# Moving the attention output product from the stage boundary into the next attention stage, into another PSUM tile

## The chip, the core and the metric

The kernel runs on one core of one Trainium2 chip. The metric is the device time of one execution, in microseconds. A core has five engines that run their own instruction lists and meet only at semaphores: TensorE (PE in the profile; its weight loads are PEld), VectorE (DVE), ScalarE (ACT), GpSimd (POOL), and SyncE (SP), which issues DMAs. [...]

## The reference

For each of 16 sequences of 256 tokens of width 128, the reference computes, from the layer-normalised input `xn`:

```python
return x + _L0_attn_ref(xn, ...) + _L0_ffn_ref(xn, ...)
```

The first part is a state-space scan: a depthwise convolution over time, step sizes by a sigmoid of a 128x128 product, and for each of 16 states the recurrence `s = exp(dt*A)*s + dt*x*b`, summed with weights `c` to y. The second is attention with a mixture of experts behind it:

```python
h = layernorm(x, ln_g, ln_b)
q, k = l2norm(h @ Wq) * q_scale, l2norm(h @ Wk) * k_scale      # 16 heads of 64
attn = softmax(causal(q @ k.T * 10))
out = (attn @ v) @ Wo                                          # 1024 -> 128
h = layernorm(out, ln_g, ln_b)
gate = softmax(h @ gate_w + gate_b)                            # 8 experts
hid = gelu(h @ w1 + b1)                                        # 128 -> 512 each
moe = sum_e gate[e] * (hid[e] @ w2[e] + b2[e])
return layernorm(moe, ln_g, ln_b)
```

All is float32. The kernel splits some operands into a high and a low float16 part (`hTh`, `hTl`; `w1h`, `w1l`; `QTh`, `QTl`, ...) and sums three products.

## The kernel before, in words

Everything is written by hand: each engine has a function that lists its instructions in order, and every dependency is an explicit wait on a counting semaphore. There is no scheduler. Each engine's list is a prologue, sixteen bodies and a tail (`bodies`, L210). Body i is a software pipeline over four sequences at once:

- **Attention stage**, `for k in range(NP + 2)`, k = 0 to 9. For sequence i and head pair k: `scores` (L381, PSUM tile S2), exponentials on ScalarE (`exps`, L673), causal selection on GpSimd, `weigh` for pair k-1 (L403, PSUM tiles O0 and O1), division on VectorE (`divide`), transposition back for pair k-2 (`turn_o`, L420) and the copy of it to SBUF on ScalarE (`copy_ot`, L678). `weigh(p)` writes the O tile that `copy_ot(p-2)` must have read. Between them stand the projections q, k and v of sequence i+1 (`project`, `project_v`), the square sums of their norms, and 7 of the 16 scan steps of sequence i (`scan`, `add_state`). The inverse roots of the norms go through ScalarE (`norm_qk`, L626; `inverse_root`, a logarithm and an exponential).
- **Expert stage**, `for m in range(NE + 2)`, m = 0 to 9. For sequence i-1: `expert_up` of expert m (PSUM tiles U0 and U1), gelus on ScalarE, `expert_down` of expert m-1, and the weighted sum on VectorE (`add_expert`). Among them, for sequence i+1: transposition of q and k (`turn_qk`, L332, PSUM tiles J0 and J1), high parts on ScalarE (`high`, L639), low parts on VectorE (`low`, L984), and products for the row maxima of the softmax (`scores_for_max`, L348, in S2). The other 9 scan steps stand here too.

`turn_qk(n)` writes tile J0 or J1 in turn, and so waits until `low(n-2)` has read it: `pe.wait_ge(t_lo, s * NL + n - 1)` (L340). `low(n)` in turn waits for `high(n)` (L987). ScalarE needs two function tables: one with exponential and logarithm in the attention stage, one with gelu and tanh in the expert stage. It loads them once per stage (`with_exp_and_ln`, L604; `with_gelu_and_tanh`, L607).

After the attention of sequence i, `output(i)` (L426) multiplies by Wo: 2 token tiles times 8 products of 128x128 in float32, 16 products in all. It runs at m = 0 of the same body, between `turn_qk` 0, 1 and `turn_qk` 2, 3, and writes S2. `copy_output` (L663) on ScalarE takes the result to `z2`, and `scores_for_max(i+1, 0)` waits for that copy, since it writes S2 as well (L353). The layer norm of the result is spread over VectorE as numbered steps (`o_step`, L1020; table `O_AT`, L1217): steps 0 and 1, the statistics, at m = 9, the rest in the next body's attention stage, from k = 1 to k = 8. It is chained with `root_o` (ScalarE, k = 0), `turn_z2` (TensorE, k = 3), `gate_logits` (TensorE, k = 5), and `gate_exps` (ScalarE, k = 7). `turn_y` and `add_y` add the scan's result to the residual, at k = 0 and k = 4. The first expert's `expert_up` ends the attention stage (k = 9).

"The boundary" below is the stretch from the last `turn_o` of an attention stage to `gated_b2` (L466), which is ready when VectorE has copied the transposed gate (`gateT`, L1066) at the end of a run of scan steps, `low` 0 to 3 and small steps.

## Time and profile before

| | |
|---|---|
| median of 3 runs | 1245.36 us (1244.53 to 1245.54) |
| profiled execution | 1244.53 us, span 1242.8 us |
| mean granted TensorE clock | 0.969 |
| TensorE busy | 1120.8 us, 90% of the span |
| VectorE busy | 1023.1 us, 82% |
| ScalarE busy | 796.3 us, 64% |
| GpSimd busy | 248.3 us, 20% |
| one body in the steady state (608.44 to 680.63 us) | 72.19 us |

The busy shares are means over the whole span. The timelines, below, show each engine's instructions in order of time; a value in brackets at the end of a row is the idle time of that engine just before it and the instruction that ended it. Matmuls overlap: a row's duration is that of the instructions from the first one's start to the last one's end, while the next group starts earlier. So the time that a group takes on TensorE is read from start to start.

### The profile page before, as it was taken

The numbers are of one execution on the slowest core, as the hardware profiler recorded it, in microseconds if no ns is written. First come the engines' busy times: TensorE is split into PE (matmuls) and PEld (weight loads), VectorE is DVE, ScalarE is ACT, GpSimd is POOL, SyncE is SP. The second block draws the span as 40 slices with busy tenths as digits, with TensorE's granted clock in tenths as the row PEclk, the third lists the DMA queues.
The fourth block names the chain that finished last, engine by engine and source line by source line (L and its number), as shares of the span: only waits on it lengthen the run. The fifth ranks groups of instructions, "written<-read, shape, count | busy, mean of one in ns | idle before, by whom it ended". The sixth has DMA issues, their size and how long they took to land.

```text
span 1242.8 us, 27742 instructions
## 1 busy us (share of the span) xinstructions
PE 1120.8 (90%) x10435; PEld 920.9 (74%) x10435; DVE 1023.1 (82%) x2710; ACT 796.3 (64%) x1868; POOL 248.3 (20%) x283
## 2 busy tenths in 40 slices
PE   4586899999999999999999999999999999999967
PEld 1364678787877878787787878778787878878867
DVE  6769689898888989888898988889898888988652
ACT  5284766758576675858667585866758585675634
POOL 1231130402113040211303021121302122130100
PEclk9596899999999999999999999999999999999989
DMA  6001000000000000000000000000000000000000
GB/s 190 5 1 43 2 1 15 2 10 6 10 6 1 15 1 10 6 10 6 1 15 1 10 6 10 6 1 14 1 11 5 10 6 6 6 6 2 5 5 5
DMA packets 18723, 14.61 MB, mean 12 GB/s; under 512 B 2408, under 2 KB 16160, under 8 KB 18592
## 3 DMA queue, kind: packets, MB, share of 16 engines
q1 hardware_dynamic: 17680, 12.76, 3.5%
q8 instruction: 84, 1.38, 0.5%
q14 instruction: 47, 0.39, 0.1%
q10 hardware_dynamic: 912, 0.09, 0.1%
HBM read 10.75 MB, written 2.10 MB: 10 GB/s over the span
## 4 chain that ended last, share of the span: by engine, by line
PE 57%; DVE 18%; ACT 17%; issue 7%; DMA 1%; SPq 0%; DVEq 0%
PE O L500 19%; PE O L416 7%; DVE st L1108 5%; PE S L399 4%; ACT P L676 4%; PE U L484 4%; PE U L485 4%; PE U L486 4%; PE S L363 3%; ACT aexp L688 3%; PE S L359 2%; PE J L344 2%; ACT raw L622 2%; ACT sq L624 2%; DVE KTl L995 2%
## 5 line engine op out<-in xcount | busy, mean ns | idle before, releaser
L703 ACT ACTIVATE hid<-U,b1c 128x256 f32<-128x256 f32 x512 | 200.7, 474 | 190.3 <-PE U L486 190.1
L500 PE MATMUL O<-w2s,hid 128*128 128x128 f32 x2048 | 251.5, 276 | 0.0
L500 PEld LDWEIGHTS O<-w2s,hid 128*128 128x128 f32 x2048 | 238.5, 192 | 2.9
L827 POOL TENSOR_SCALAR_AFFINE_SELECT P<-P 128x512 f32<-128x512 f32 x128 | 82.5, 645 | 767.7 <-ACT P L676 767.7
L416 PE MATMUL O<-Vx,P 128*128 128x66 f32 x1536 | 197.5, 278 | 19.5 <-ACT OT L682 19.4
L416 PEld LDWEIGHTS O<-Vx,P 128*128 128x128 f32 x1536 | 181.0, 191 | 35.7 <-issue 26.1
L1108 DVE TENSOR_TENSOR_SCAN st<-aexp,u 128x256 f32<-128x256 f32 x256 | 203.9, 797 | 2.7 <-ACT aexp L688 2.7
L819 POOL TENSOR_TENSOR raw<-raw,nr 128x512 f32<-128x512 f32 x128 | 151.3, 1210 | 146.9 <-DVE nr L981 120.3
L1118 DVE SCALAR_TENSOR_TENSOR y<-st,bc,y 128x256 f32<-128x256 f32 x240 | 143.0, 596 | 8.3 <-issue 0.2
L1079 DVE SCALAR_TENSOR_TENSOR acc<-O,gate,acc 128x128 f32<-128x128 f32 x256 | 77.9, 346 | 87.2 <-PE O L500 85.2
L484 PE MATMUL U<-h2h,w1h 128*128 128x256 f16 x512 | 140.6, 275 | 0.0
L485 PE MATMUL U<-h2l,w1h 128*128 128x256 f16 x512 | 140.6, 275 | 0.0
L486 PE MATMUL U<-h2h,w1l 128*128 128x256 f16 x512 | 140.5, 274 | 0.0
L1007 DVE TENSOR_REDUCE mxn<-S 128x2 f32<-128x256 f32 (+1 forms) x256 | 129.9, 549 | 5.8 <-PE S L363 5.7
L676 ACT ACTIVATE P<-S 128x768 f32<-128x768 f32 x128 | 103.6, 809 | 21.8 <-PE S L399 21.4
L688 ACT ACTIVATE aexp<-dt,negA 128x256 f32<-128x256 f32 x256 | 116.6, 513 | 0.0
L682 ACT ACTIVATE OT<-O 128x256 f32<-128x256 f32 x128 | 48.8, 381 | 67.7 <-PE O L423 67.4
L962 DVE TENSOR_REDUCE ssq<-sq 128x8 f32<-128x512 f32 x128 | 86.6, 677 | 5.9 <-ACT sq L624 5.9
L309 PE MATMUL J<-wh,hTh 128*128 128x512 f16 x192 | 74.3, 387 | 16.2 <-ACT Vx L636 14.5
L344 PE MATMUL J<-ident,raw 128*128 128x128 f32 x512 | 72.0, 287 | 8.9 <-POOL raw L819 4.8
L622 ACT ACTIVATE raw<-J 128x512 f32<-128x512 f32 x128 | 76.5, 597 | 2.9 <-PE J L311 2.7
L624 ACT ACTIVATE sq<-J 128x512 f32<-128x512 f32 x128 | 78.0, 609 | 0.0
(162 smaller groups left out, 2031.2 us busy)
## 6 DMA issues: line engine op xcount, KB each, us to landing
xin<-in_L_attn_x SPq DMA_DIRECT2D x16, 128.0 KB, 2.2
xres<-in_L_attn_x SPq DMA_DIRECT2D x16, 128.0 KB, 2.4
hid<-in_L_ffn_w SPq DMA_DIRECT2D x2, 1024.0 KB, 6.0
out_dram<-fin SPq DMA_DIRECT2D x16, 128.0 KB, 1.8
raw<-in_L_ffn_Wq SPq DMA_DIRECT2D x1, 512.0 KB, 4.5
raw<-in_L_ffn_Wk SPq DMA_DIRECT2D x1, 512.0 KB, 6.5
raw<-in_L_ffn_Wv SPq DMA_DIRECT2D x1, 512.0 KB, 7.4
wos<-in_L_ffn_Wo SPq DMA_DIRECT2D x1, 512.0 KB, 11.0
```

Of the source, the lines that this page charges most:

```text
L416: last = mm(dst, P32[:, p % 3, a, c0:c0 + P], Vx[:, kb, 2 * p + a, :], start=(kb == 0), stop=(kb == t))
L484: mm(dst, w1h[:, f:f + P], h2h[:, :], start=True, stop=False)
L485: mm(dst, w1h[:, f:f + P], h2l[:, :], start=False, stop=False)
L486: last = mm(dst, w1l[:, f:f + P], h2h[:, :], start=False, stop=True)
L500: last = mm(O[e % 2][:, t * P:(t + 1) * P], hid[:, e % 2, m, t * P:(t + 1) * P], w2s[:, e * FC + m, :], start=(m == 0), stop=(m == FC - 1))
L676: fn(P32[:, p % 3, :, 0:SEQ + P], S2[:, :, 0:SEQ + P], ACT.Exp).then_inc(ex_done, 1)
L688: fn(aexp[:, d, :], dt[:, :], ACT.Exp, scale=negA[:, d:d + 1]).then_inc(a_done, 1)
L703: fn(hid[:, e % 2, f % FC, :], U[q % 2][:, m * SEQ:(m + 1) * SEQ], ACT.Gelu_apprx_tanh, bias=b1c[:, f:f + 1], scale=1.0 / WS).then_inc(gel ...
L819: nc.gpsimd.tensor_tensor(group, group, nr[:, j * 8:(j + 1) * 8].unsqueeze(2).broadcast_to([P, 8, DH]), ALU.mult).then_inc(unit, 1)
L1007: V.tensor_reduce(mxn[:, t, g, hh:hh + DH + 2:DH + 1], S2[:, :, t * P:(2 * t + 1) * P], AX.X, ALU.max, negate=True).then_inc(mx_done, 1)
L1108: V.tensor_tensor_scan(st[:, d % 2, :], aexp[:, d, :], u[:, :], 0.0, ALU.mult, ALU.add).then_inc(scan_done, 1)
L1118: V.scalar_tensor_tensor(y[:, s % 2, :], st[:, d % 2, :], bc[:, d:d + 1], y[:, s % 2, :], ALU.mult, ALU.add).then_inc(y_done, 1)
```

## The change

- `output` is split by token tile, and the two halves go to the next body's attention stage, k = 0 and k = 1. They write U0 instead of S2; the wait of `scores_for_max` on the copy goes.
- `turn_y` moves from k = 0 to k = 3 and writes U0; `turn_z2` from k = 3 to k = 6; `gate_logits` from k = 5 to k = 7.
- ScalarE: `copy_output` moves to k = 2 of the next body, `root_o` from k = 0 to k = 4, `gate_exps` from k = 7 to k = 9. `copy_v(2)` goes ahead of the last `copy_ot`. `high` 0 and 1 go from ahead of the gelu table load to behind the first expert's four gelus.
- VectorE: `o_step` 0 and 1 go to k = 3, 2 to 5 to k = 5, 6 to 8 to k = 7, 9 to 11 to k = 8, 12 and 13 to m = 0. Two scan steps are one k earlier. `add_y` goes to k = 5. `low` 0 and 1 go behind scan step 7, instead of into it.
- The tail gets both halves of the last `output`.

The diff (`expert_up(i-1, 0)` keeps its place in the order: the end of the k loop is the beginning of the m loop):

```diff
--- before.py
+++ after.py
@@ -350,7 +350,6 @@
                 pe.wait_ge(t_hi, s * NL + 2 * (p // 2) + 2)
                 if p == 0:
                     from_one(pe, ex_done, s * NP)
-                    from_one(pe, wo_copied, s)
                 else:
                     pe.wait_ge(mx_done, s * 2 * NP + 2 * p)
                 for t in range(T):
@@ -423,33 +422,33 @@
                     last = tr(O[p % 2][:, t * P:(t + 1) * P], On[:, p % 2, t, :], ident[:, :])
                 last.then_inc(ot_ready, 1)
 
-            def output(s):
-
-                pe.wait_ge(ot_done, (s + 1) * NP)
-                pe.wait_ge(ex_done, (s + 1) * NP)
-                for t in range(T):
-                    for m in range(HD // P):
-                        last = mm(S2[:, 0, t * P:(t + 1) * P], OT[:, m, t * P:(t + 1) * P],
-                                  wos[:, m, :], start=(m == 0), stop=(m == HD // P - 1))
-                last.then_inc(wo_ready, 1)
+            def output(s, t, before):
+                if t == 0:
+                    pe.wait_ge(ot_done, (s + 1) * NP)
+                    if before:
+                        pe.wait_ge(gelu_done, s * NE * FC)
+                for m in range(HD // P):
+                    last = mm(U[0][:, t * P:(t + 1) * P], OT[:, m, t * P:(t + 1) * P],
+                              wos[:, m, :], start=(m == 0), stop=(m == HD // P - 1))
+                if t == T - 1:
+                    last.then_inc(wo_ready, 1)
 
             def turn_y(s):
                 pe.wait_ge(y_done, (s + 1) * DS)
-                from_one(pe, gelu_done, s * NE * FC)
-                for t in range(T):
-                    last = tr(U[1][:, t * P:(t + 1) * P], y[:, s % 2, t * P:(t + 1) * P], ident[:, :])
+                pe.wait_ge(wo_copied, s + 1)
+                for t in range(T):
+                    last = tr(U[0][:, t * P:(t + 1) * P], y[:, s % 2, t * P:(t + 1) * P], ident[:, :])
                 last.then_inc(y_tr, 1)
 
             def turn_z2(s):
                 pe.wait_ge(o_vec, s * KO + 10)
-                from_one(pe, gelu_done, s * NE * FC)
+                pe.wait_ge(xy_done, s + 1)
                 for t in range(T):
                     last = tr(U[0][:, t * P:(t + 1) * P], z2[:, t, :], ident[:, :])
                 last.then_inc(o_tr, 1)
 
             def gate_logits(s):
                 pe.wait_ge(o_vec, s * KO + 11)
-                pe.wait_ge(xy_done, s + 1)
                 for t in range(T):
                     last = mm(U[1][:, t * NE:(t + 1) * NE], h2T[:, t * P:(t + 1) * P], gws[:, :],
                               start=True, stop=True)
@@ -545,22 +544,22 @@
                     if new and k >= NP:
                         project_v(i + 1, 2 * (k - NP))
                         project_v(i + 1, 2 * (k - NP) + 1)
-                    if old and k == 0:
+                    if old and k < T:
+                        output(i - 1, k, older)
+                    if old and k == 3:
                         turn_y(i - 1)
-                    if old and k == 3:
+                    if old and k == 6:
                         turn_z2(i - 1)
-                    if old and k == 5:
+                    if old and k == 7:
                         gate_logits(i - 1)
                     if k >= 2:
                         turn_o(i, k - 2)
-                    if old and k == 9:
+                for m in range(NE + 2):
+                    if old and m == 0:
                         expert_up(i - 1, 0)
-                for m in range(NE + 2):
                     if new and m in TURN_AT:
                         turn_qk(i + 1, TURN_AT[m])
                         turn_qk(i + 1, TURN_AT[m] + 1)
-                    if m == 0:
-                        output(i)
                     if old and m == 1:
                         turn_gate(i - 1, (i + 1) * NP)
                     if new:
@@ -582,6 +581,8 @@
                         pe.wait_ge(w1_low, 2)
 
             def tail():
+                output(LAST, 0, True)
+                output(LAST, 1, True)
                 turn_y(LAST)
                 turn_z2(LAST)
                 gate_logits(LAST)
@@ -662,8 +663,7 @@
 
             def copy_output(s):
                 act.wait_ge(wo_ready, s + 1)
-                from_one(act, o_tr, s)
-                fn(z2[:, :, :].rearrange("p t d -> p (t d)"), S2[:, 0, 0:SEQ], ACT.Copy).then_inc(wo_copied, 1)
+                fn(z2[:, :, :].rearrange("p t d -> p (t d)"), U[0][:, 0:SEQ], ACT.Copy).then_inc(wo_copied, 1)
 
             def gate_exps(s):
                 act.wait_ge(o_vec, s * KO + 17)
@@ -747,6 +747,8 @@
                 for k in range(NP + 2):
                     if k >= 3:
                         copy_ot(i, k - 3)
+                    if old and k == 2:
+                        copy_output(i - 1)
                     if k < NP:
                         exps(i, k)
                     if k == 0:
@@ -755,7 +757,7 @@
                         copy_raw(i + 1, k - 1)
                     if older and k == 0:
                         last_norm(i - 2)
-                    if old and k == 0:
+                    if old and k == 4:
                         root_o(i - 1)
                     if newer and k == 5:
                         norm(i + 2)
@@ -767,24 +769,21 @@
                     if new and k == 9:
                         copy_v(i + 1, 0)
                         copy_v(i + 1, 1)
-                    if old and k == 7:
+                    if old and k == 9:
                         gate_exps(i - 1)
+                if new:
+                    copy_v(i + 1, 2)
                 copy_ot(i, NP - 1)
                 if new:
-                    copy_v(i + 1, 2)
                     copy_v(i + 1, 3)
                     norm_qk(i + 1, 1)
-                    high(i + 1, 0)
-                    high(i + 1, 1)
                 with_gelu_and_tanh()
                 for m in range(NE + 2):
                     if not old and m in (2, 6):
                         split_w1(m // 4)
                     if old and m == 0:
                         gelus(i - 1, m)
-                    if m == 0:
-                        copy_output(i)
-                    if new and m > 0 and m in TURN_AT:
+                    if new and m in TURN_AT:
                         high(i + 1, TURN_AT[m])
                         high(i + 1, TURN_AT[m] + 1)
                     if old and 1 <= m < NE:
@@ -797,6 +796,7 @@
 
             def tail():
                 last_norm(LAST - 1)
+                copy_output(LAST)
                 root_o(LAST)
                 gate_exps(LAST)
                 with_gelu_and_tanh()
@@ -1145,7 +1145,7 @@
                 dve.wait_ge(xb_done, s + 1)
                 dve.wait_ge(y_tr, s + 1)
                 from_one(dve, e_vec, s * KE)
-                V.tensor_tensor(xy[:, :, :].rearrange("p t d -> p (t d)"), U[1][:, 0:SEQ],
+                V.tensor_tensor(xy[:, :, :].rearrange("p t d -> p (t d)"), U[0][:, 0:SEQ],
                                 xb[:, :, :].rearrange("p t d -> p (t d)"), ALU.add).then_inc(xy_done, 1)
 
             def prologue():
@@ -1214,8 +1214,8 @@
 
             E_AT = {0: (0, 1), 1: (2, 3, 4), 2: (5, 6), 3: (7,)}
             G_AT = {0: (0, 1), 4: (2,), 8: (3, 4, 5)}
-            O_AT = {1: (2,), 2: (3, 4, 5), 4: (6, 7), 5: (8,), 6: (9, 10, 11), 8: (12, 13)}
-            SCAN_AT = {1: 0, 3: 1, 5: 2, 6: 3, 7: 4, 8: 5, 9: 6}
+            O_AT = {3: (0, 1), 5: (2, 3, 4, 5), 7: (6, 7, 8), 8: (9, 10, 11)}
+            SCAN_AT = {1: 0, 2: 1, 4: 2, 6: 3, 7: 4, 8: 5, 9: 6}
 
             def body(i, older, old, new, newer):
                 for k in range(NP + 2):
@@ -1234,7 +1234,7 @@
                     if older:
                         for n in E_AT.get(k, ()):
                             e_step(i - 2, n)
-                    if old and k == 4:
+                    if old and k == 5:
                         add_y(i - 1)
                     if old:
                         for n in O_AT.get(k, ()):
@@ -1246,6 +1246,9 @@
                         scan(i, SCAN_AT[k])
                         add_state(i, SCAN_AT[k])
                 for m in range(NE + 2):
+                    if old and m == 0:
+                        o_step(i - 1, 12)
+                        o_step(i - 1, 13)
                     if old and m == 2:
                         o_step(i - 1, 15)
                     if old and m >= 2:
@@ -1253,13 +1256,11 @@
                     if m < NE + 1:
                         scan(i, m + 7)
                         if new and m == 0:
-                            low(i + 1, 0)
-                            low(i + 1, 1)
                             norm_step(i + 1, 1, 1)
                             norm_step(i + 1, 1, 2)
                             norm_step(i + 1, 1, 3)
                         add_state(i, m + 7)
-                    if new and m > 0 and m in TURN_AT:
+                    if new and m in TURN_AT:
                         low(i + 1, TURN_AT[m])
                         low(i + 1, TURN_AT[m] + 1)
                     if old and m == 1:
@@ -1284,15 +1285,12 @@
                     if new and m == 9:
                         step_inputs(i + 1, 0)
                         step_inputs(i + 1, 1)
-                    if m == 9:
-                        o_step(i, 0)
-                        o_step(i, 1)
 
             def tail():
                 for n in range(8):
                     e_step(LAST - 1, n)
                 add_y(LAST)
-                for n in range(2, 16):
+                for n in range(16):
                     o_step(LAST, n)
                 for e in range(NE):
                     add_expert(LAST, e)
```

TensorE at the boundary (bodies 1 to 14), before: `turn_qk` is L344, `output` is L432, `turn_gate` is L463. J0 and J1 are the PSUM tiles of `turn_qk`.

```order
L486 MATMUL U1<-h2h,w1l 128x256
L344 MATMUL J0<-ident,raw 128x128 [waits v_done,unit]
L344 MATMUL J0<-ident,raw 128x128 x3
L344 MATMUL J1<-ident,raw 128x128 [waits v_done,unit]
L344 MATMUL J1<-ident,raw 128x128 x3
L432 MATMUL S2<-wos,OT 128x128 [waits ex_done,ot_done]
L432 MATMUL S2<-wos,OT 128x128 x15
L344 MATMUL J0<-ident,raw 128x128 [waits t_lo,unit]
L344 MATMUL J0<-ident,raw 128x128 x3
L344 MATMUL J1<-ident,raw 128x128 [waits t_lo,unit]
L344 MATMUL J1<-ident,raw 128x128 x3
L463 MATMUL O1<-ident,gate 128x128 [waits ot_done,o_vec]
```

And of the changed kernel:

```order
L485 MATMUL U1<-h2h,w1l 128x256
L344 MATMUL J0<-ident,raw 128x128 [waits v_done,unit]
L344 MATMUL J0<-ident,raw 128x128 x3
L344 MATMUL J1<-ident,raw 128x128 [waits v_done,unit]
L344 MATMUL J1<-ident,raw 128x128 x3
L344 MATMUL J0<-ident,raw 128x128 [waits t_lo,unit]
L344 MATMUL J0<-ident,raw 128x128 x3
L344 MATMUL J1<-ident,raw 128x128 [waits t_lo,unit]
L344 MATMUL J1<-ident,raw 128x128 x3
L462 MATMUL O1<-ident,gate 128x128 [waits ot_done,o_vec]
```

The sixteen products of L432 have left; the second pair of L344, which waits on `t_lo`, now stands directly behind the first.

ScalarE at the same place, before. L636 is `copy_v`, L612 and L614 are `norm_qk`, L645 to L649 are `high` 0 and 1 and then 2 and 3, L703 the gelus, L666 `copy_output`.

```order
L612 ACTIVATE nln<-ssq,eps_l2 128x32
L614 ACTIVATE ny<-nln 128x32
L645 ACTIVATE QTh<-J0,wcol 128x256
L646 ACTIVATE QTh<-J0,wcol 128x256
L649 ACTIVATE KTh<-J1 128x512
L608 ACT_TABLE_LOAD
L703 ACTIVATE hid<-U0,b1c 128x256 x2
L703 ACTIVATE hid<-U1,b1c 128x256 x2
L666 ACTIVATE z2<-S2 128x256
L645 ACTIVATE QTh<-J0,wcol 128x256
L646 ACTIVATE QTh<-J0,wcol 128x256
```

And of the changed kernel (L646 to L650 are `high`, L609 is the table load):

```order
L613 ACTIVATE nln<-ssq,eps_l2 128x32
L615 ACTIVATE ny<-nln 128x32
L609 ACT_TABLE_LOAD
L703 ACTIVATE hid<-U0,b1c 128x256 x2
L703 ACTIVATE hid<-U1,b1c 128x256 x2
L646 ACTIVATE QTh<-J0,wcol 128x256
L647 ACTIVATE QTh<-J0,wcol 128x256
L650 ACTIVATE KTh<-J1 128x512
```

The table load and the four gelus now stand ahead of `high` 0 and 1.

VectorE from k = 6 to k = 7, before: L981 is the last step of the norms of q and k, L1045 to L1054 are `o_step` 9 to 11, L1108 and L1118 a scan step, L1013 and L1016 `divide`.

```order
L981 SCALAR_TENSOR_TENSOR nr<-nw,ny 128x32
L1045 TENSOR_TENSOR gl<-U1,gbrow 128x16
L1050 TENSOR_REDUCE gm<-gl 128x2
L1054 TENSOR_SCALAR gl<-gl,gm 128x8 x2
L1108 SCALAR_TENSOR_TENSOR st<-aexp,u 128x256
L1118 SCALAR_TENSOR_TENSOR y<-st,bc,y 128x256
L1013 RECIPROCAL rr<-O1 128x4
L1016 TENSOR_TENSOR On<-O1,rr 128x256
L962 TENSOR_REDUCE ssq<-sq 128x8
L1108 SCALAR_TENSOR_TENSOR st<-aexp,u 128x256
```

And of the changed kernel (L1035 to L1042 are `o_step` 6 to 8):

```order
L981 SCALAR_TENSOR_TENSOR nr<-nw,ny 128x32
L1108 SCALAR_TENSOR_TENSOR st<-aexp,u 128x256
L1118 SCALAR_TENSOR_TENSOR y<-st,bc,y 128x256
L1013 RECIPROCAL rr<-O1 128x4
L1016 TENSOR_TENSOR On<-O1,rr 128x256
L962 TENSOR_REDUCE ssq<-sq 128x8
L1035 TENSOR_SCALAR h2T<-U0,cols 128x256
L1039 CAST h2h<-h2T 128x256
L1042 TENSOR_TENSOR h2l<-h2T,h2h 128x256
L1108 SCALAR_TENSOR_TENSOR st<-aexp,u 128x256
```

`o_step` 9 to 11 have left k = 6, and 6 to 8 have come to k = 7, ahead of its scan step; 9 to 11 follow at k = 8.

## Rows read from the trace of the kernel before

**Rows 1.** The page: busy time of each engine, and the clock slices.

```profile
PE 1120.8 (90%) x10435; PEld 920.9 (74%) x10435; DVE 1023.1 (82%) x2710; ACT 796.3 (64%) x1868; POOL 248.3 (20%) x283
...
PEclk9596899999999999999999999999999999999989
```

**Rows 2.** Timeline of TensorE, start of body 8's attention stage (start us, us).

```profile
640.20 0.38 PE L440 MATMUL U<-ident,y 128*128 128x128 f32 x2
...
640.54 0.28 PE L399 MATMUL S<-mT,sel 64*128 64x256 bf16 x2
...
643.44 0.28 PE L399 MATMUL S<-mT,sel 64*128 64x256 bf16 x2
...
647.73 1.52 PE L416 MATMUL O<-Vx,P 128*128 128x66 f32 x12 [0.34 <-ACT OT L682]
```

**Rows 3.** Timeline of TensorE, end of that attention stage.

```profile
656.19 0.51 PE L454 MATMUL U<-gws,h2T 128*128 128x8 f32 x4
...
661.24 1.52 PE L416 MATMUL O<-Vx,P 128*128 128x66 f32 x12 [0.39 <-ACT OT L682]
...
670.14 0.44 PE L423 MATMUL O<-ident,On 128*128 128x128 f32 x2 [0.29 <-DVE On L1016]
```

**Rows 4.** Timeline of ScalarE, the first step of that attention stage.

```profile
641.09 0.28 ACT L612 ACTIVATE oln<-omv,eps_ln 128x2 f32<-128x2 f32 x1
...
641.51 0.89 ACT L688 ACTIVATE aexp<-dt,negA 128x256 f32<-128x256 f32 x2
```

**Rows 5.** Timeline of VectorE in that attention stage.

```profile
652.09 0.72 DVE L1039 CAST h2h<-h2T 128x256 f16<-128x256 f32 x1
...
654.21 0.42 DVE L1042 TENSOR_TENSOR h2l<-h2T,h2h 128x256 f16<-128x256 f32 x1
...
660.06 0.19 DVE L974 SCALAR_TENSOR_TENSOR nu<-ny,nve 128x32 f32<-128x32 f32 x1 [2.87 <-ACT ny L614]
...
661.03 0.36 DVE L1054 TENSOR_SCALAR gl<-gl,gm 128x8 f32<-128x8 f32 x2
...
667.59 0.36 DVE L1062 TENSOR_SCALAR gate<-ge,grs 128x8 f32<-128x8 f32 x2
```

**Rows 6.** Timeline of TensorE across the boundary of the two stages.

```profile
671.73 1.04 PE L344 MATMUL J<-ident,raw 128*128 128x128 f32 x8
...
672.60 3.74 PE L432 MATMUL S<-wos,OT 128*128 128x128 f32 x32
...
676.17 1.04 PE L344 MATMUL J<-ident,raw 128*128 128x128 f32 x8
...
679.99 0.71 PE L469 MATMUL O<-b2s,gateT 8*128 8x128 f32 x4 [0.65 <-DVE gateT L1066]
```

**Rows 7.** Timeline of ScalarE across the same boundary.

```profile
672.37 0.47 ACT L645 ACTIVATE QTh<-J,wcol 128x256 f16<-128x256 f32 x1
...
673.71 1.28 ACT L608 ACT_TABLE_LOAD   x1
...
675.00 1.57 ACT L703 ACTIVATE hid<-U,b1c 128x256 f32<-128x256 f32 x4
...
676.44 0.40 ACT L666 ACTIVATE z<-S 128x256 f32<-128x256 f32 x1
```

**Rows 8.** Timeline of VectorE across the same boundary.

```profile
673.24 0.48 DVE L990 SCALAR_TENSOR_TENSOR QTl<-J,wcol,QTh 128x256 f16<-128x256 f32 x1 [0.63 <-ACT QTh L646]
...
674.63 0.18 DVE L974 SCALAR_TENSOR_TENSOR nu<-ny,nve 128x32 f32<-128x32 f32 x1
...
675.57 1.53 DVE L1108 TENSOR_TENSOR_SCAN st<-aexp,u 128x256 f32<-128x256 f32 x1
...
679.53 0.41 DVE L1066 COPY gateT<-O 128x256 f32<-128x256 f32 x1
```

**Rows 9.** Timeline of TensorE in body 0.

```profile
105.01 0.50 PE L359 MATMUL S<-KTh,QTh 64*128 64x128 f16 x4 [2.85 <-DVE mxn L1007]
```

**Rows 10.** Stretches in body 0: us, busy time by engine, PEclk, DMA.

```profile
104.00:106.00 2.00, 0.99 (x9) 0.71 (x10) 1.97 (x4) 0.29 (x1) 1.13 (x2) 0.57 0.00 0
```

## The prediction

> **What bounds the kernel now.** I read the page first, then the timelines of one steady body (body 8) engine by engine, last the stretches with the clock. TensorE is busy 90% of the span, and its clock is full in every slice of the steady state [rows 1]. So the steady body of 72.19 us is nearly all TensorE work, and the question is where the few gaps are. At the start of the attention stage there is almost none: step k = 1 starts at 640.54 directly behind the y transposes of 640.20, the next at 643.44; the first visible wait is the 0.34 us at 647.73, where the weighing waits for ScalarE's copy of O [rows 2]. At its end there are more: 0.39 us before 661.24 for the same reason, and 0.29 us before the last `turn_o` at 670.14, for VectorE's division [rows 3].
>
> The boundary is another matter. From `turn_o` at 670.14 to `gated_b2` at 679.99 it takes 9.85 us, and ends in a wait of 0.65 us for `gateT` on VectorE [rows 3, 6]. VectorE itself has no gap there after its 0.63 us wait for ScalarE's first `high` at 673.24 until `gateT` at 679.53 [rows 8]. So the boundary is set by the chain ScalarE `high`, VectorE `low` and what is queued behind it. The Wo product, 3.57 us from 672.60 to 676.17 [rows 6], fills time in which TensorE would otherwise stand: it costs next to nothing where it is.
>
> **The change, part by part.**
>
> The output product at its new place. TensorE does the same 16 products: 3.57 us by start to start [rows 6]. In k = 0 and 1 they stand where there is nearly no gap to fill. They cover the wait before 640.54 (at most 0.12 us, since the two transposes before it take some 0.2 of the 0.34 us) and give ScalarE time to catch up, which closes the gap at 647.73: 0.34 us of idle and the drain before it, 0.5 us in all [rows 2]. So 3.57 - 0.1 - 0.5 = about 3.0 us longer. The least that I can defend is 3.57 less all visible waits of the stage (0.1, 0.5, 0.5 at 661.24, 0.4 at 670.14), about 2.1; the most 3.57.
>
> `copy_output` at k = 2 stands ahead of `exps(2)`. What waits behind it on ScalarE needs `scores(2)`, which TensorE issues after the product anyway: nothing. The wait of `turn_y` on it at k = 3 is met long before: nothing.
>
> `root_o` moves to k = 4 on ScalarE. It takes 0.42 us (641.09 to 641.51 [rows 4]). At its old place at k = 0 it cost nobody. At k = 4 it stands ahead of the copy of O that the next weighing waits for. The nearest row is that of 661.24: there `norm_qk`, a pair of the same kind, stands in the same relation and makes TensorE idle 0.39 us [rows 3]. So +0.35, between 0 and 0.5.
>
> VectorE at the end of the stage. At 660.06 it resumes after 2.87 us of waiting for ScalarE [rows 5]; whatever is moved ahead of that point is free. From there its list runs without a gap to the last division, for which TensorE waits at 670.14. Behind that point come `o_step` 6 to 8 (`h2h` 0.72, `h2l` 0.42 [rows 5], `h2T` estimated as between them, and a little overlap: 1.5 us). Out go steps 12 and 13 (0.36 and a reciprocal, 0.46 together [rows 5]). Steps 9 to 11 (the last of them at 661.03 [rows 5]) only go from k = 6 to k = 8. That is +1.0 on the chain. Against it, `turn_z2` and `gate_logits` (some 0.2 and, at 656.19, at most 0.51 [rows 3]), 0.6 us in all, leave the part of TensorE's list that leads to 660.06, so the chain starts that much earlier; and an `add_state` moves out from under GpSimd's work on `raw`, an estimated 0.2. Net +0.2, between 0 and +1.
>
> Attention stage: 3.0 + 0.35 + 0.2 = +3.5 us a body (rounded down).
>
> The boundary. ScalarE now does one `copy_v` less behind the last `copy_ot`, so the norms end, and the table load starts, at 671.9 instead of `high` at 672.37 [rows 7]. Then the load (673.71 to 675.00, 1.29), the four gelus (675.00 to 676.44, 1.44), and `high` 0. From the first `high` to the `low` behind it takes 0.87 (672.37 to 673.24 [rows 7, 8]). So `low(0)` starts at 671.9 + 1.29 + 1.44 + 0.87 = 675.5, 2.3 us later than now. It takes two instructions, 0.9 us to the signal [rows 8]. The second pair of transpositions, which needs it, starts at 676.45: the product in front of it is gone, and yet it starts no earlier than the 676.17 of before [rows 6]. Behind that wait stand `turn_gate`, `scores_for_max(0)` and `expert_up(1)`; no engine gains. VectorE takes 6.29 us from `low(0)` to `gateT` now (673.24 to 679.53). The norm steps and one `add_state`, 0.94 us from 674.63 to 675.57 [rows 8], go ahead of `low(0)`, into its wait, and up to 0.6 more comes back where a scan step now escapes GpSimd (the scan at 675.57 takes 1.53 beside it). That leaves 4.75 to 5.35; with 4.85, `gateT` is at 680.35 and `gated_b2` at 680.8, against 679.99. So +0.8, between 0 (if the waits overlap better) and +1.4. The gain of the removed product is nil: what is late next is `low(0)`.
>
> The clock. TensorE then idles from 672.6 to 676.45, 3.85 us, in every one of these bodies. In body 0 an idle of 2.85 us before 105.01 [rows 9] is followed by a mean granted clock of 0.57 in the stretch 104 to 106 [rows 10], so most of it was at 1.2 GHz of 2.4. I expect the same here. TensorE's work from the second pair of transpositions to `gated_b2` is some 3.0 us (676.17 to 679.99 less the wait [rows 6]) at full clock and 6.0 at half. From 676.45 that ends at 679.5 at full clock, with 1.3 us to spare before `gateT`, and at 682.5 at half, 1.7 late. The clock will come back on the way, so I take 0.7, between 0 and 1.7 plus what the first expert loses.
>
> The Trainium skill, page "TensorE: Matmul & The Clock Gate", section "HAM oscillation — how this bites in real kernels", has the rule that bursts of matmuls with waits between them begin cold each time, and that the loss is the throttled time times one half. By it all 14 boundaries would pay; if this held for all 6 us of such work, the formula would give 3 us each, of which the 1.3 us to spare hides a part. No steady boundary of the trace has so long an idle, so the rows neither show nor exclude it there.
>
> The ends. Body 15 gains at its boundary, where no `high` or `low` exists, up to the product's 3.57 us, and loses about as much in its attention stage. The tail's product runs beside VectorE's last norm steps, and the statistics behind it add a microsecond. Body 0 has no gelus between load and `high`. I take 0, within 4 us either way.
>
> **The sum.** 3.5 + 0.8 + 0.7 = 5.0 us in each of bodies 1 to 14: 70 us. The profiled execution took 1244.53 us, so 1314.5; the median of the runs is 0.8 above it: 1315.
>
> **The rivals.**
>
> *The clock holds.* Then 4.3 us a body, 60 us: 1305. For it: the clock is full in all steady slices [rows 1]. Against it: the row of 105.01.
>
> *The attention stage absorbs what it can, and the boundary stays as long as it is.* 2.1 to 2.6 us a body, 36 us at the upper value: 1281. For it: the boundary ends on VectorE in either kernel. Against it: later `high`, and more VectorE work behind 660.06.
>
> *TensorE sets the boundary* (the other side). If `low(0)` were not what is waited for, the boundary would lose the product and the 0.65 us wait, 4.2 us, against +3.5 in the attention stage: -0.7 a body, 10 us: 1235, faster. It decides from the point where `low(0)` is done before the first pair of transpositions ends, at 672.6. Even in the present order `low(0)` only starts at 673.24 [rows 8], so little speaks for it.
>
> *The freeing of S2 does it, or nothing does.* `scores_for_max(0)` no longer waits for the copy. The trace shows no such wait to be won: it starts behind other work. Time as before: 1245.
>
> *The clock stays low into the experts.* The first expert's eight and twelve products then cost their time again, 3.5 us more a body: 1364.
>
> **Chances.** The forecast 0.55, its own range 1302 to 1330; the clock holds 0.2; the cheap variant 0.12; TensorE sets the boundary 0.06; nothing 0.02; the clock stays low 0.05. The range must leave out no more than 2 in 10: from 1281, where the cheap variant stands, to 1338, which is 6.6 us a body (the upper bounds of boundary or clock, not both). What a measurement can tell from no change is about 0.2% here. Faster 0.06, within it 0.02, slower 0.92.
>
> **What the changed profile would show.** The body's period goes to 76.5 to 77.5 us. TensorE: the two halves of the product at the start of the attention stage with no wait that is won, an idle of 3 to 4 us at the second pair of L344, released by VectorE's `low` (L990 or L992), and a clock below full behind it. ScalarE: table load, gelus, then `high`, with `high` waiting for nobody. VectorE: a wait of 1 us or more for `QTh` in place of 0.63. The prediction is wrong if that idle at the second pair is under 1 us, if the attention stage grows by less than 2 us, or if the clock stays full.

## The result: slower by 7.3%

The changed kernel takes 1336.22 us (median of 4 runs, 1334.99 to 1337.26), the kernel before 1245.35 us beside it. The ratio is 1.0731, with a 95% interval of 1.0712 to 1.0749. The prediction was 1315, with a range of 1281 to 1338. So the time lies in the range, near its upper end, and above the 1302 to 1330 that the prediction named as the forecast's own: 91 us more where 70 were forecast.

The page of the changed kernel, same parts as in [rows 1], then the chain's shares and one group of part 5:

```profile
span 1335.2 us, 27712 instructions
...
PE 1166.4 (87%) x10435; PEld 948.6 (71%) x10435; DVE 1017.0 (76%) x2710; ACT 807.9 (61%) x1868; POOL 243.2 (18%) x283
...
PEclk9595999899999989989899998989999898999889
...
PE 69%; ACT 13%; DVE 12%; issue 5%; POOL 0%; SPq 0%; DMA 0%; DVEq 0%; POOLq 0%; ACTq 0%
...
L344 PE MATMUL J<-ident,raw 128*128 128x128 f32 x512 | 82.7, 313 | 65.3 <-DVE QTl L992 59.9
```

TensorE issues as many instructions as before (x10435) and is busy longer, with a lower busy share. Its clock is no longer full in every steady slice, and the mean granted clock is 0.931 instead of 0.969. The group L344, the transpositions of q and k, has got 65.3 us of idle in front of it, 59.9 of them released by VectorE's `low` (L992). In the kernel before that idle was 8.9 us.

To see where the time went I cut each body in three by TensorE's starts: the attention stage from the second transposition of maxima (`turn_max(1)`: L377 before, L376 now) to the last `turn_o`, the boundary from there to `gated_b2`, the experts from there to the next body's `turn_max(1)`. The means are over bodies 2 to 13, and the period is the mean of these bodies.

| us | attention | boundary | period |
|---|---|---|---|
| before | 30.87 | 9.93 | 72.28 |
| changed | 35.21 | 11.83 | 78.53 |
| difference | +4.34 | +1.90 | +6.25 |

The mean of the boundary before holds one odd body: it takes 9.83 to 9.85 us in every body but the third, which takes 10.87 (more on it at the end). The experts take 31.48 us in either kernel. From the same starts, bodies 1 to 14 together grew by 88.2 us (before, they stand between 131.81 and 1143.73 us; now between 133.73 and 1233.83), what lies before them by 1.9, and what lies behind them by 2.4: together the growth of the span.

TensorE of the changed kernel in body 8 (start us, us, ..., idle before):

```profile
685.89 1.95 PE L431 MATMUL U<-wos,OT 128*128 128x128 f32 x16
687.77 0.28 PE L398 MATMUL S<-mT,sel 64*128 64x256 bf16 x2
...
690.57 1.95 PE L431 MATMUL U<-wos,OT 128*128 128x128 f32 x16
...
703.19 1.52 PE L415 MATMUL O<-Vx,P 128*128 128x66 f32 x12 [0.34 <-ACT OT L682]
...
720.15 0.44 PE L422 MATMUL O<-ident,On 128*128 128x128 f32 x2 [0.54 <-DVE On L1016]
...
721.74 1.04 PE L344 MATMUL J<-ident,raw 128*128 128x128 f32 x8
726.63 1.23 PE L344 MATMUL J<-ident,raw 128*128 128x128 f32 x8 [3.86 <-DVE QTl L992]
...
731.48 0.71 PE L468 MATMUL O<-b2s,gateT 8*128 8x128 f32 x4
```

The halves of the Wo product (L431) stand at 685.89 and 690.57. The next step starts 1.88 us behind the first, and the second is as long: the full price. The wait for ScalarE's copy that [rows 2] has before the weighing of k = 3 is gone; instead one of 0.34 us stands at 703.19, in k = 5, behind `root_o`. The last `turn_o` waits 0.54 us at 720.15 [rows 3 has 0.29]. Then the two pairs of L344: in [rows 6] the product filled the time between them, here TensorE idles 3.86 us.

ScalarE in the same stretch:

```profile
721.99 1.28 ACT L609 ACT_TABLE_LOAD   x1
723.28 1.57 ACT L703 ACTIVATE hid<-U,b1c 128x256 f32<-128x256 f32 x4
724.72 0.49 ACT L646 ACTIVATE QTh<-J,wcol 128x256 f16<-128x256 f32 x1
```

The table load, the four gelus, and only then `high` 0: in [rows 7] `high` 0 came first. VectorE:

```profile
712.07 0.32 DVE L1039 CAST h2h<-h2T 128x256 f16<-128x256 f32 x1
712.42 1.15 DVE L1042 TENSOR_TENSOR h2l<-h2T,h2h 128x256 f16<-128x256 f32 x1
...
725.61 0.48 DVE L990 SCALAR_TENSOR_TENSOR QTl<-J,wcol,QTh 128x256 f16<-128x256 f32 x1 [1.59 <-ACT QTh L647]
...
730.58 0.41 DVE L1066 COPY gateT<-O 128x256 f32<-128x256 f32 x1
```

`low(0)` starts at 725.61 after 1.59 us of waiting [rows 8: 0.63], and `gateT` is at 730.58. The row of 712.42 is `h2l`: 1.15 us where [rows 5] has 0.42. It runs while GpSimd multiplies `raw`:

```profile
711.20 4.66 POOL L819 TENSOR_TENSOR raw<-raw,nr 128x512 f32<-128x512 f32 x4
```

And the clock across the boundary (us, busy time by engine, PEclk, DMA):

```profile
725.00:728.00 3.00, 1.37 (x10) 1.06 (x10) 2.39 (x4) 1.77 (x5) 3.00 (x4) 1.00 0.01 3
728.00:731.00 3.00, 3.00 (x20) 2.12 (x20) 2.96 (x7) 1.31 (x4) 0.99 (x1) 0.52 0.00 0
```

The granted clock was still full from 725 to 728, and in the three microseconds from 728 it was at half for nearly all the time (0.52). In body 8 that is late enough to cost little: from 720.15 to 731.48 the boundary takes 11.33 us. So it is in bodies 1, 4, 8 and 11 (11.27 to 11.33). In the other ten of the fourteen the clock had fallen before the second pair of L344, which then takes 1.94 instead of 1.23 us, and the boundary lasts some 12 us. The rows of body 9 show it:

```profile
804.69 1.94 PE L344 MATMUL J<-ident,raw 128*128 128x128 f32 x8 [3.86 <-DVE QTl L992]
...
810.32 0.71 PE L468 MATMUL O<-b2s,gateT 8*128 8x128 f32 x4
```

### The profile page after: what moved, and what is told of

The parts are those of the page before. It is cut to its first block, busy times and chain, and to the rows that moved or that the text cites. A ratio compares the mean times of both kernels' runs of the same rounds, so it can differ in the third digit from the quotient of the medians.

```text
span 1335.2 us, 27712 instructions
## 1 busy us (share of the span) xinstructions
PE 1166.4 (87%) x10435; PEld 948.6 (71%) x10435; DVE 1017.0 (76%) x2710; ACT 807.9 (61%) x1868; POOL 243.2 (18%) x283
## 4 chain that ended last, share of the span: by engine, by line
PE 69%; ACT 13%; DVE 12%; issue 5%; POOL 0%; SPq 0%; DMA 0%; DVEq 0%; POOLq 0%; ACTq 0%
PE O L499 17%; PE O L415 8%; PE S L398 6%; PE U L431 4%; PE U L483 4%; PE U L484 4%; PE U L485 4%; PE J L344 4%; PE S L362 3%; DVE st L1108 3%; PE S L358 3%; PE J L309 2%; ACT P L676 2%; PE J L311 2%; PE J L310 2%
## 5 line engine op out<-in xcount | busy, mean ns | idle before, releaser
L703 ACT ACTIVATE hid<-U,b1c 128x256 f32<-128x256 f32 x512 | 202.3, 473 | 203.1 <-PE U L485 202.4
L1108 DVE TENSOR_TENSOR_SCAN st<-aexp,u 128x256 f32<-128x256 f32 x256 | 199.3, 778 | 4.8 <-ACT aexp L688 4.8
L819 POOL TENSOR_TENSOR raw<-raw,nr 128x512 f32<-128x512 f32 x128 | 141.4, 1133 | 141.1 <-DVE nr L981 114.7
L483 PE MATMUL U<-h2h,w1h 128*128 128x256 f16 x512 | 148.7, 290 | 0.2 <-ACT hid L703 0.2
L484 PE MATMUL U<-h2l,w1h 128*128 128x256 f16 x512 | 148.2, 289 | 0.0
L485 PE MATMUL U<-h2h,w1l 128*128 128x256 f16 x512 | 147.5, 288 | 0.0
L344 PE MATMUL J<-ident,raw 128*128 128x128 f32 x512 | 82.7, 313 | 65.3 <-DVE QTl L992 59.9
L1118 DVE SCALAR_TENSOR_TENSOR y<-st,bc,y 128x256 f32<-128x256 f32 x240 | 129.9, 541 | 8.0
L344 PEld LDWEIGHTS J<-ident,raw 128*128 128x128 f32 x512 | 68.7, 162 | 70.8 <-POOL raw L819 65.8
L1013 DVE RECIPROCAL rr<-O 128x4 f32<-128x4 f32 x128 | 22.9, 179 | 81.9 <-PE O L415 81.9
```

The costliest lines, as they stand in the source:

```text
L344: last = tr(J[n % 2][:, (a * T + t) * P:(a * T + t + 1) * P], raw[:, chunk(t, kind, half), c0:c0 + P], ident[:, :])
L483: mm(dst, w1h[:, f:f + P], h2h[:, :], start=True, stop=False)
L484: mm(dst, w1h[:, f:f + P], h2l[:, :], start=False, stop=False)
L485: last = mm(dst, w1l[:, f:f + P], h2h[:, :], start=False, stop=True)
L703: fn(hid[:, e % 2, f % FC, :], U[q % 2][:, m * SEQ:(m + 1) * SEQ], ACT.Gelu_apprx_tanh, bias=b1c[:, f:f + 1], scale=1.0 / WS).then_inc(gel ...
L819: nc.gpsimd.tensor_tensor(group, group, nr[:, j * 8:(j + 1) * 8].unsqueeze(2).broadcast_to([P, 8, DH]), ALU.mult).then_inc(unit, 1)
```

## The experiments

Two theories stood against each other. Mine: the product was hidden at the boundary, which VectorE and ScalarE set, and is not hidden in the attention stage; the boundary got longer by the later `high` and by the clock. The rival: the boundary was a TensorE stretch, and the loss comes from the moved small steps. Each kernel was timed beside the kernel before, whose median differed a little from time to time (1245.4 to 1247.9 us). So the table gives the ratio to the kernel before beside it, and where the text gives a gain in two numbers, the lower is the difference of the medians and the higher that of the ratios. The stage lengths are means over bodies 2 to 13 of one execution, as above.

| kernel | us | ratio to before (95%) | attention | boundary | period |
|---|---|---|---|---|---|
| before, thin product | 1247.29 | 1.0002 (0.9989 to 1.0014) | 30.89 | 9.99 | 72.62 |
| changed, thin product | 1283.44 | 1.0288 (1.0269 to 1.0307) | 32.12 | 11.44 | 75.04 |
| changed, high first | 1301.10 | 1.0429 (1.0410 to 1.0447) | 35.21 | 9.35 | 76.05 |
| changed, filler | 1322.58 | 1.0600 (1.0577 to 1.0622) | 35.30 | 10.84 | 77.62 |
| changed, h2l late | 1332.28 | 1.0684 (1.0666 to 1.0701) | 34.80 | 12.20 | 78.52 |
| changed, high first, h2l late | 1287.17 | 1.0322 (1.0305 to 1.0338) | 34.34 | 9.33 | 75.15 |
| changed, h2l late, filler | 1311.29 | 1.0526 (1.0511 to 1.0542) | 34.44 | 10.84 | 76.76 |
| changed, high first, h2l late, gateT early | 1286.07 | 1.0326 (1.0307 to 1.0344) | 34.34 | 9.30 | 75.12 |
| before, gateT early | 1236.60 | 0.9917 (0.9902 to 0.9931) | 30.87 | 9.15 | 71.50 |
| before, gateT early, copies and experts early | 1218.72 | 0.9769 (0.9752 to 0.9785) | 30.88 | 7.89 | 70.26 |

### The product's price at its old and at its new place

The same edit in both kernels, one of eight products per token tile:

```diff
-                    for m in range(HD // P):
+                    for m in range(1):
```

In the kernel before:

> The kernel before, with the Wo product cut from 16 products to 2 (one of eight per token tile; the rest of the sum is left out), at its old place at the boundary. It takes 3.1 us of TensorE work out of each body. Theory (the product was hidden there, VectorE's low and gateT chain ends the boundary): the boundary stays at 9.85 us in bodies 1 to 14, only body 15 gains up to 3.1: 1241 to 1245 us. Rival (TensorE's work sets the boundary too): 15 times 3.1 less, about 1199 us.

It measured 1247.29 us, a ratio of 1.0002, and so just above the 1241 to 1245 that the theory gave: taking away seven eighths of the product brings nothing. TensorE at the boundary of body 8:

```profile
676.04 0.61 PE L432 MATMUL S<-wos,OT 128*128 128x128 f32 x4
677.70 1.22 PE L344 MATMUL J<-ident,raw 128*128 128x128 f32 x8 [1.05 <-DVE QTl L992]
...
680.44 0.34 PE L359 MATMUL S<-KTh,QTh 64*128 64x128 f16 x4 [1.29 <-ACT z L666]
...
683.43 0.71 PE L469 MATMUL O<-b2s,gateT 8*128 8x128 f32 x4 [1.02 <-DVE gateT L1066]
```

TensorE now waits 1.05 us for `low(0)`, 1.29 us for ScalarE's copy of the product, and 1.02 us for `gateT`; `gated_b2` stands 9.84 us behind `turn_o`, within 0.01 us of the kernel before [rows 3, 6]. The rival falls. So it is in eleven of the fourteen bodies. In bodies 4 and 9 the boundary got longer (10.08 and 10.34 us); in body 9 the granted clock is 0.65 and 0.50 in the two stretches of two microseconds behind the waits. Body 3 keeps the 10.85 us that it has in the kernel before too, but there the clock fell behind the wait for `gateT` and stayed low into the experts, which took 34.62 instead of 31.48 us:

```profile
318.00:322.00 4.00, 3.00 (x13) 2.77 (x14) 2.30 (x6) 0.00 (x0) 0.82 (x2) 0.64 0.00 0
322.00:326.00 4.00, 4.00 (x24) 3.10 (x24) 2.07 (x6) 0.00 (x0) 0.00 (x0) 0.51 0.00 0
```

The ratio of 1.0002 is itself a sum: body 15, whose boundary has no `low` in it, gained 2.2 us (7.68 to 5.45), and the low clock cost 3.9 in bodies 3, 4 and 9. The proof is in the eleven boundaries that stayed as they were.

In the changed kernel:

> The changed kernel with the same cut: 2 of the 16 products, at the new place, k = 0 and 1 of the attention stage. Theory (nothing hides the product there, bar the ScalarE waits that come back): 2.5 to 3.1 us less in each of 15 bodies, 1290 to 1299 us. Rival (the attention stage grew because of the moved VectorE and ScalarE steps, the product fills waits): less than 1 us a body, above 1321 us.

It measured 1283.44 us, 53 to 55 us below the changed kernel (0.044 in the ratio). That is a bigger gain than either theory gave. The attention stage fell from 35.21 to 32.12 us, 3.09 of the 3.12 us that were taken out (seven eighths of 3.57): nothing came back as a wait. This theory holds, and my lower end of 2.5 was too low. In the 15 attention stages that carry a product that makes 46 us; the boundary's mean also fell by 0.4 in each of 14 bodies, another 5, since the clock fell later: the second pair of transpositions took 1.94 us in three bodies instead of ten, and the boundary is 11.33 to 11.35 us in eleven. TensorE in body 8:

```profile
660.56 0.38 PE L431 MATMUL U<-wos,OT 128*128 128x128 f32 x2
660.90 0.28 PE L398 MATMUL S<-mT,sel 64*128 64x256 bf16 x2
```

A half now takes 0.34 us to the next start.

### high ahead of the table load

```diff
                     norm_qk(i + 1, 1)
+                    high(i + 1, 0)
+                    high(i + 1, 1)
                 with_gelu_and_tanh()
...
-                    if new and m in TURN_AT:
+                    if new and m > 0 and m in TURN_AT:
                         high(i + 1, TURN_AT[m])
```

> The changed kernel with ScalarE's high 0 and 1 back ahead of the table load; all else as changed. Theory (the second pair of transpositions waits for low(0), which waits for high(0) behind load and gelus): TensorE's idle there falls from 3.86 us to about 2, the boundary from 12 to about 9.6 us: 2.3 us a body over 14 bodies, about 1304 us. Rival (the boundary is long because of the moved gate steps on VectorE, or the clock alone): 1325 us or more.

It measured 1301.10 us, 35 to 38 us less (0.030 in the ratio), against 32 expected. The boundary lasts 9.35 us in the mean, less than the kernel before's, and 9.20 where the clock stays full. So all of the boundary's growth hangs on where `high` stands, the clock's part included. TensorE, body 8:

```profile
706.69 1.94 PE L344 MATMUL J<-ident,raw 128*128 128x128 f32 x8 [2.18 <-POOL raw L821]
...
711.30 0.71 PE L468 MATMUL O<-b2s,gateT 8*128 8x128 f32 x4
```

The idle is down from 3.86 to 2.18 us. The row names GpSimd as its end, but the count of GpSimd's multiplications that this transposition waits for is the one that the first pair needed already; it waits for `low(0)` too, whose last part starts at 706.07 and takes 0.47. The clock still falls, in eight boundaries of fourteen: this pair took 1.94 us.

### Filling the idle: what the clock costs

```diff
                         turn_qk(i + 1, TURN_AT[m] + 1)
+                    if old and new and m == 0:
+                        pe.wait_ge(ex_done, (i + 1) * NP)
+                        for n in range(16):
+                            mm(S2[:, 0, 0:P], ident[:, :], wos[:, n % 8, :], start=True, stop=True)
```

> The changed kernel with 16 products of 128x128 in float32 added behind the first pair of transpositions in bodies 1 to 14, whose result nobody reads: 3.57 us of TensorE work into its idle of 3.86 us. Theory (the idle lowers the clock, the matmuls after it pay): the clock stays full, gated_b2 waits for gateT, the boundary falls from 11.3 to 12.1 us to about 10.9: 1320 to 1325 us, faster with more work. Rival (the clock costs nothing, since VectorE ends the boundary): 1336 us, or more by the part of the filler that does not fit.

It measured 1322.58 us: 14 to 16 us faster (0.0131 in the ratio) for 3.57 us of useless work a body. TensorE and then its clock, body 8:

```profile
714.47 3.74 PE L566 MATMUL S<-wos,ident 128*128 128x128 f32 x32
718.50 1.22 PE L344 MATMUL J<-ident,raw 128*128 128x128 f32 x8 [0.29 <-DVE QTl L996]
...
722.91 0.71 PE L468 MATMUL O<-b2s,gateT 8*128 8x128 f32 x4 [1.06 <-DVE gateT L1070]
```

```profile
718.00:719.00 1.00, 0.71 (x6) 0.43 (x5) 1.00 (x3) 0.00 (x0) 1.00 (x2) 1.00 0.00 0
720.00:721.00 1.00, 1.00 (x14) 0.80 (x11) 0.96 (x2) 0.49 (x2) 0.86 (x1) 1.00 0.00 0
```

The filler (L566) closes the idle to 0.29 us, the clock stays full, and `gated_b2` waits 1.06 us for `gateT`. From 712.01 to 722.91 the boundary takes 10.90 us, and 10.89 to 10.90 in ten of the fourteen bodies. So the boundary's growth splits in two: 1.0 us from the later `low(0)` (10.89 less 9.85), and 0.9 us from the clock (the mean of 11.83 less 10.89). In the other four, bodies 2, 6, 10 and 14, the clock fell inside the attention stage, which took 36.2 us in bodies 6 and 14, and their boundaries are shorter (10.51 to 10.77). The longest wait of TensorE in the ten microseconds before such a fall, in body 6, is 0.57 us.

### h2l beside GpSimd

```diff
-            O_AT = {3: (0, 1), 5: (2, 3, 4, 5), 7: (6, 7, 8), 8: (9, 10, 11)}
+            O_AT = {3: (0, 1), 5: (2, 3, 4, 5), 7: (6, 7), 8: (8, 9, 10, 11)}
```

> The changed kernel with one VectorE step, o_step 8 (h2l), moved from k = 7 to k = 8, out from beside GpSimd's four multiplications on raw. In the changed kernel it took 1.15 us there against 0.42 in the kernel before. Theory (the end of the attention stage is VectorE's chain, and h2l waits for GpSimd's instruction): the last turn_o comes 0.7 us earlier in 14 bodies, about 1326 us. Rival (TensorE's and ScalarE's chain of copies ends the stage, h2l only fills slack): 1336 us.

It measured 1332.28 us, 4 to 6 us less (0.0047 in the ratio): between the two. The trace shows why. In the even bodies the attention stage went from some 35.2 to 34.34 us, as the theory says, with `h2l` back at its length, first row below. In the odd ones it stayed at 35.2 to 35.3, since the clock was at half in part of the stage, as in these two microseconds of body 9:

```profile
715.67 0.42 DVE L1042 TENSOR_TENSOR h2l<-h2T,h2h 128x256 f16<-128x256 f32 x1
```

```profile
793.00:794.00 1.00, 1.00 (x4) 0.40 (x3) 1.00 (x3) 0.00 (x0) 0.69 (x1) 0.50 0.00 0
794.00:795.00 1.00, 1.00 (x4) 0.41 (x3) 0.93 (x6) 0.00 (x0) 0.00 (x0) 0.50 0.00 0
```

And what the even bodies won in this stage they lost behind it: their boundary took 12.31 us, with its second pair of transpositions at half clock. So the period of bodies 2 to 13 is 78.52 us, where the changed kernel has 78.53, and 2.0 of the 3.3 us by which the span got shorter came in body 14.

To tell the step from the clock, the same edit was run with the filler:

> The changed kernel with h2l at k = 8 and with the filler of 16 products behind the first pair of transpositions. The first alone won only 4 us: its trace shows attention stages of 34.34 us, as expected, beside others of 35.27 us in which the clock was at 0.50 for some 3 us. Theory (the clock ate the rest of the gain, and falls less with the filler): attention stage 34.34 us and boundary 10.9 us in nearly all bodies, 14 times 0.85 less than the filler alone (1322.6): about 1311 us. Rival (h2l is worth 4 us whatever the clock does): 1318 us.

1311.29 us, as the theory has it: 34.35 us of attention and 10.90 of boundary in nearly all bodies. So `h2l` beside GpSimd costs some 0.85 us a body (35.19 in most bodies of the filler alone, less 34.35), and in the run without filler the clock had eaten all of it in bodies 2 to 13. The clock still fell once, in body 9's attention stage (35.36 us), with no wait above 0.56 us in the nine microseconds before; what brings that about stays open.

### Both, and the gate's copy

> The changed kernel with both: high 0 and 1 ahead of the table load, and o_step 8 at k = 8. Theory: the two gains add up, 1336 less 32 less 10, about 1294 us; what is left over the kernel before is the product in the attention stage. Rival: the one hides the other, no better than the better of the two alone.

1287.17 us: 49 to 51 us below the changed kernel (0.0409 in the ratio), where the two alone gave 35 to 38 and 4 to 6. Together they give more than the sum, since the attention stage now is 34.34 us in each of bodies 2 to 13. What is left over the kernel before is 3.47 us in the attention stage, of which seven eighths of the product make 3.09 by the thin run; the rest is its last eighth and the other moved steps. The boundary is 0.6 us shorter than before.

The last step was to use the chain that the study had shown. VectorE's copy `gateT` (`o_step` 14) is what `gated_b2` waits for, and `low` 2 and 3 stand ahead of it though nobody needs them for long:

```diff
                 for m in range(NE + 2):
...
+                    if old and m == 1:
+                        o_step(i - 1, 14)
                     if new and m > 0 and m in TURN_AT:
                         low(i + 1, TURN_AT[m])
                         low(i + 1, TURN_AT[m] + 1)
-                    if old and m == 1:
-                        o_step(i - 1, 14)
```

In the kernel before:

> The kernel before with one swap on VectorE: at m = 1 the copy gateT stands ahead of low 2 and 3 instead of behind them. Theory (gated_b2 waits for gateT at the end of VectorE's chain): the wait of 0.65 us before gated_b2 goes, 14 bodies gain 0.6 to 0.8 us each, 1234 to 1237 us. Rival (another wait, the gelus or low, takes its place): 1245 us.

1236.60 us, faster by 0.8%. The boundary is 9.13 us in nearly every body, 0.72 less. TensorE's row of `gated_b2` has no wait any more:

```profile
676.56 0.71 PE L469 MATMUL O<-b2s,gateT 8*128 8x128 f32 x4
```

So from here on TensorE's own list ends the boundary, and the product, which is part of it, is no longer hidden in full. How much of it could be won in this kernel was not measured.

In the improved changed kernel the same swap did not help:

> The changed kernel with high 0 and 1 ahead of the table load, h2l at k = 8, and gateT ahead of low 2 and 3 on VectorE, the swap that was worth 0.72 us a body in the kernel before. Theory (with high early, the boundary ends on VectorE's chain here too, 9.2 to 9.5 us, and TensorE's own work there leaves room): 0.7 to 1.0 us a body less than without the swap (1287.2), 1273 to 1277 us. Rival (TensorE, without the product, already waits elsewhere, for low(0), and that wait is unchanged): 1285 us or more.

1286.07 us, a ratio that can't be told from 1.0322. The rival's number, but not its reason. Two consecutive bodies, 8 and 9, TensorE and its clock:

```profile
698.70 1.94 PE L344 MATMUL J<-ident,raw 128*128 128x128 f32 x8 [2.18 <-POOL raw L821]
...
703.38 0.71 PE L468 MATMUL O<-b2s,gateT 8*128 8x128 f32 x4
```

```profile
774.00 1.23 PE L344 MATMUL J<-ident,raw 128*128 128x128 f32 x8 [2.18 <-POOL raw L821]
...
777.28 0.71 PE L468 MATMUL O<-b2s,gateT 8*128 8x128 f32 x4
```

```profile
699.00:701.00 2.00, 2.00 (x12) 1.67 (x10) 1.97 (x3) 2.00 (x7) 2.00 (x2) 0.50 0.00 0
774.00:776.00 2.00, 2.00 (x20) 1.49 (x21) 1.97 (x3) 1.99 (x7) 2.00 (x2) 1.00 0.00 0
```

The wait of 2.18 us is the same in both. In body 9 the clock stays full and the boundary takes 8.08 us, against 9.20 at full clock without the swap: the swap works. In body 8 the clock is at half, the transpositions take 1.94 us, TensorE's own work ends last, and the boundary takes 9.48 us. Only bodies 4 and 9 are of the fast kind; in the other twelve the clock falls and the boundary takes 9.47 to 9.65 us. The swap wins only where the clock lets it, and the clock fell more often than in the kernel without the swap, where behind the same idle it held in six bodies of fourteen. Why it holds in one body and not in the next stays open.

### A version that beats both

The kernel before with the swap and three moves at the end of the attention stage: `copy_v` 0 and 1 ahead of the copy of O for pair 6, `copy_v` 2 and 3 ahead of that for pair 7, and the first `expert_up` ahead of the last `turn_o`.

```diff
 # ScalarE
                 for k in range(NP + 2):
+                    if new and k == 9:
+                        copy_v(i + 1, 0)
+                        copy_v(i + 1, 1)
                     if k >= 3:
                         copy_ot(i, k - 3)
...
+                if new:
+                    copy_v(i + 1, 2)
+                    copy_v(i + 1, 3)
                 copy_ot(i, NP - 1)
 # TensorE
+                    if old and k == 9:
+                        expert_up(i - 1, 0)
                     if k >= 2:
                         turn_o(i, k - 2)
-                    if old and k == 9:
-                        expert_up(i - 1, 0)
```

(The lines at their old places are removed, and the swap is in it as above.)

> The kernel before with that swap, and at the end of the attention stage: copy_v 0 and 1 ahead of the copy of O for pair 6, copy_v 2 and 3 ahead of that for pair 7, and the first expert_up ahead of the last turn_o. Theory: the wait of 0.97 us for copy_v 0 goes, expert_up fills the wait for VectorE's last division, norm_qk and high 0 come some 1 us earlier, and low(0) no longer waits: another 1.0 to 1.4 us a body beyond the swap, 1215 to 1222 us. Rival (VectorE's list sets this stretch and only its one wait of 0.63 can be won, less its knock-on): 1226 to 1230 us.

1218.72 us, 2.3% faster than the kernel before (0.9752 to 0.9785), in the middle of the theory's range. TensorE and VectorE, body 8:

```profile
657.57 0.44 PE L423 MATMUL O<-ident,On 128*128 128x128 f32 x2
...
658.71 3.74 PE L432 MATMUL S<-wos,OT 128*128 128x128 f32 x32
...
665.38 0.71 PE L469 MATMUL O<-b2s,gateT 8*128 8x128 f32 x4
```

```profile
659.35 0.68 DVE L1109 TENSOR_TENSOR_SCAN st<-aexp,u 128x256 f32<-128x256 f32 x1
659.96 0.46 DVE L991 SCALAR_TENSOR_TENSOR QTl<-J,wcol,QTh 128x256 f16<-128x256 f32 x1
...
663.83 1.08 DVE L1119 SCALAR_TENSOR_TENSOR y<-st,bc,y 128x256 f32<-128x256 f32 x1
664.84 0.41 DVE L1067 COPY gateT<-O 128x256 f32<-128x256 f32 x1
```

`low(0)` follows the scan step at once, without the 0.63 us of [rows 8]. `gateT` stands ahead of `low` 2 and 3, and `gated_b2` comes 7.81 us behind `turn_o`, with the product in its old place and no wait in front. The attention stage, which now holds the first `expert_up`, stayed at 30.88 us. The three moves were not tested one by one.

## Why the prediction came out as it did

- **What bounds the kernel: right.** The boundary was set by ScalarE and VectorE and hid the product: 1.0002 without seven eighths of it.
- **The product in the attention stage: right.** Forecast 3.0 us; the thin product shows 3.09 of 3.12 us paid, and the wait of k = 3 went as forecast.
- **`root_o` at k = 4: right in place.** Its wait of 0.34 us stands at 703.19 where 0.35 was forecast. It was not tested alone.
- **VectorE at the end of the stage: mis-sized.** Forecast +0.2 net. The step that failed is the 1.5 us for `o_step` 6 to 8, priced with the durations of their old place. From the start of `h2T` to the scan step behind `h2l` they take 1.99 us (711.50 to 713.49). `h2l` had run while GpSimd was idle (0.42); at k = 7 it stands beside GpSimd's multiplications on `raw`, and takes 1.15 in all 14 bodies. `h2h` errs the other way: its 0.72 of [rows 5] was taken beside GpSimd's selection (652.03 to 652.67), and the new place has 0.32. With `h2l` moved away, the stage is 0.85 us shorter. I had seen the same effect for the scan steps and credited a gain from it, not the loss. With 0.85 more than the 3.47 that are left, the stage grew by 4.3 instead of 3.5. It was inside the term's bounds (0 to +1).
- **The boundary at full clock: right in its mechanism, a little low.** `low(0)` starts 5.46 us behind `turn_o` (720.15 to 725.61), where 5.36 was forecast. With a full clock the boundary takes 10.90 us in body 8, that is +1.05 against +0.8.
- **The clock: right in kind, a little low.** The idle is 3.86 us against 3.85 forecast. In the mean it cost 0.9 us a body against 0.7, and nothing in the experts.
- **The bounds: one was worked out wrongly.** The least of 2.1 us for the product took off "all visible waits of the stage", but left out two that the same timeline has: 0.56 us before the weighing at 664.38 (for the copy of O) and 0.97 us before the projection at 668.39 (for the copy of v). They would not have been filled: both stand in the changed kernel too (0.56 at 713.53, 0.96 at 718.14).
- **The period: missed.** It was to be 76.5 to 77.5 us, and is 78.53.
- **The ends: missed.** They grew by 4.3 us (1.9 before body 1, 2.4 behind body 14) against 0 within 4. In body 15 the attention stage grew by 3.1 us, but the boundary gave back only 1.3 of the product's 3.57; the tail behind it grew by 0.6. What lengthens the stretch before body 1 was not followed up.

The sum: over bodies 1 to 14 the kernel grew by 88.2 us, 6.3 a body, where 70 were forecast. Of the 18 us between, the attention stage has some 12 (4.34 less 3.5, 14 times), and the boundary with its clock 6 (1.90 less 1.5). With the 4.3 us of the ends that is 22 us of the span; between the medians, 1336 and 1315, it is 21. All misses go the same way, so none hid another; the time is inside the range because the range was wide enough for their sum. Of the rivals, "the clock holds" fell with the half clock in the stretch of 728 to 731, "the boundary stays as long as it is" with the 11.83 us, and "TensorE sets the boundary" with the thin product of the kernel before.

The rule of the Trainium skill that the prediction cited ("TensorE: Matmul & The Clock Gate", section "HAM oscillation — how this bites in real kernels") speaks of a cold start after each wait. The trace agrees in ten boundaries of fourteen, where the second pair ran at half clock behind the idle of 3.86 us; in the other four it took 1.23 us at a granted clock of 1.00, and the clock fell behind it. Behind the idle of 2.18 us the clock fell in twelve boundaries of fourteen with high first, h2l late and gateT early, and in eight of fourteen with high first alone. The prediction's estimate by the page's formula was 3 us a body, less a part of the 1.3 us to spare; the runs show 0.9.

## What to carry to other kernels

Before moving work off a busy engine's list, ask whether it fills a wait there: a product that costs 3.57 us of TensorE time was free at a place that another engine's chain sets, and cost all of it one stage later. Price a moved step with the durations of its new neighbourhood, since what runs beside it on GpSimd can make it nearly three times as long. And follow the chain that really ends a stretch: in the kernel before, moving one 0.4 us copy forward on VectorE brought 0.8% of the time, where taking out 3.1 us of product a body brought nothing.
